# The first attention stage unrolled over its 64 units, with rounding in pairs, one layer norm for two, and three buffers for the projections

### What does this kernel compute?

```python
# x: (8, 128, 256), ctx: (8, 128, 256)
x = x + tanh(g_xattn[0]) * attn(layernorm(x), ctx, ...)
x = x + tanh(g_ffn[0]) * experts(layernorm(x), ...)
...
def attn(hidden_states, cond, ...):
    ln_out = _ln(hidden_states, ln_w, ln_b)
    q = _ln(_fp8_linear(ln_out, wq, wq_scale, q_in_scale))     # 16 heads
    k = _ln(_fp8_linear(ln_out, wk, wk_scale, k_in_scale))     # 8 groups
    v = _fp8_linear(ln_out, wv, wv_scale, v_in_scale)
    core = _gqa(q, k, v)
    qx = _ln(_fp8_linear(ln_out, wqx, wqx_scale, qx_in_scale))
    kx, vx = split(cond @ w_kv_x.T)
    xout = _gqa(qx, _ln(kx), vx)
    catq = _div_clamp_fp8(concatenate([core, xout]), proj_smooth)
    return einsum('bsi,oi->bso', catq, wproj) * (proj_in_scale * proj_w_scale)

def _fp8_linear(x, wq, w_scale, in_scale):
    xq = _div_clamp_fp8(x, in_scale)       # clip to +-448, bf16, then rounded to fp8
    return einsum('bsi,oi->bso', xq * in_scale, wq) * w_scale
```

### What does the change do?

`schedule` is now a plain loop over 64 units plus the drain, written out on every engine, so all waits are on constants. The two layer norms of the input are folded into one, with constants that carry both epsilons. The lags are new: norms and transposes both two units back, in VectorE's step ahead of the rounding and no longer at its end; `raw` has three buffers. Rounding of the outputs is done in pairs of units in place in `CAT` (three pair buffers), one lag later, and the second projection of a pair runs in one step. The preparation of the next batch is spread over single steps and writes to a second buffer of `XQ`; the context is read in place. The weights are loaded straight to where `WL` will stand, without staging buffers, and the transfers of the other batches come later in the queue.

```diff
-CONSTS = (-0.5, EPS, 0.5, 1.0 / DH, 0.25, 0.5, 1.0 / DM, 0.25)
+CONSTS = (-0.5, EPS, 0.5, 1.0 / DH, 0.25, 0.5, 1.0 / DM, 0.25,
+          0.5, (1.0 + EPS) / DM, 0.25 * (1.0 + EPS), EPS * EPS)
...
+        wraw = place("wraw", [P, G, KD, 768], F32, at=region1 + 4 * G * KD * 768)
...
-        raw = place("raw", [P, 2, 2, 384], F32)
+        raw = place("raw", [P, 3, 2, 384], F32)
...
-        stage = place("stage", [P, 3, 768], F32)
-        XQ = place("XQ", [P, 4, KD, P], F32R)
-        CT = place("CT", [P, KD, P], F32)
+        XQ = place("XQ", [P, 2, 4, KD, P], F32R)
         lnT = place("lnT", [P, KD, P], F32)
-        n12 = place("n12", [P, 2, DM], F32)
+        n2 = place("n2", [P, DM], F32)
         qy = place("qy", [P, 1024], BF16)
         qm = place("qm", [P, 1024], BF16)
-        cy = place("cy", [P, 2, 512], BF16)
-        cm = place("cm", [P, 512], BF16)
-        CAT = place("CAT", [P, 2, 4, P], BF16)
+        CAT = place("CAT", [P, 3, 2, 4, P], BF16)
+        cm = place("cm", [P, 1024], BF16)
...
-        LAG_NORM, LAG_T, LAG_S, LAG_EXP, LAG_PT, LAG_O, LAG_ROUND, LAG_F = 1, 2, 3, 4, 5, 6, 7, 8
-        def schedule(eng, step):
-            for g in range(G):
-                step(0, g, 0)
-            with eng.Fori(1, NB - 1) as b:
-                for g in range(G):
-                    step(b, g, 1)
-            for g in range(G):
-                step(NB - 1, g, 2)
-            for g in range(LAG_F):
-                step(NB, g, 3)
-        def unit(b, g, lag, kind):
-            if kind == 0 and g < lag or kind == 3 and g >= lag:
-                return None
-            ub = b if g >= lag else b - 1
-            return G * b + (g - lag), (g - lag) % G, ub
+        LAG_STATS, LAG_NORM, LAG_T, LAG_S, LAG_EXP, LAG_PT, LAG_O, LAG_ROUND, LAG_ADD, LAG_F = 1, 2, 2, 3, 4, 5, 6, 7, 8, 9
+        UNITS = NB * G
+        def schedule(step):
+            for n in range(UNITS + LAG_F):
+                step(n, lambda lag, n=n: n - lag if 0 <= n - lag < UNITS else None)
+        def pair_end(u):
+            return u if u is not None and u % 2 else None
+        FIRST_PREP = ("stats", 2), ("norm", 3), ("T", 4), ("scale0", 5), ("scale1", 5), ("clip", 6), ("and", 6), \
+            ("magic", 6), ("add", 6), ("finish0", 7), ("finish1", 7)
+        NEXT_PREP = ("stats", -4), ("norm", -3), ("T", -1), ("scale0", 0), ("scale1", 1), ("clip", 2), ("and", 3), \
+            ("magic", 4), ("add", 5), ("finish0", 6), ("finish1", 7)
+        def prep_at(n, name):
+            for c in range(1, NB):
+                if n == G * (c - 1) + dict(FIRST_PREP if c == 1 else NEXT_PREP)[name]:
+                    return c
+            return None
+        HIGH_AT = {0: 3, 1: 4, 2: 5, 3: 6, 4: 7}
+        LOW_AT = {0: 2, 1: 3, 2: 4, 3: 5, 4: 6, 5: 7}
+        TOKENS_AT = UNITS + 1
...
-            n = 0
             for g in range(G):
-                for k in range(KD):
-                    if n >= 3:
-                        sp.wait_ge(wh_done, n - 2)
-                        sp.wait_ge(wl_done, n - 2)
-                    sp.dma_start(stage[:, n % 3, 0:768], wqkv_in[:, g, k, :]).then_inc(stage_in[n % 3], 16)
-                    n += 1
+                if g == 0:
+                    for k in range(KD):
+                        sp.dma_start(wraw[:, g, k], wqkv_in[:, g, k, :]).then_inc(wraw_in[k], 16)
+                else:
+                    sp.dma_start(wraw[:, g], wqkv_in[:, g]).then_inc(wx_in[g], 16)
                 sp.dma_start(WX[:, g], wkvx_in[:, g]).then_inc(wx_in[g], 16)
-                if g == 0:
+                if g == 4:
                     sp.dma_start(X[:, 1:NB, :], x_in[1:NB].rearrange("b p d -> p b d")).then_inc(x_in_s[1], 16)
-                    sp.dma_start(CTXT[:, 1:NB], ctxT_in[:, 1:NB]).then_inc(ctx_in_s[1], 16)
+            sp.dma_start(CTXT[:, 1:NB], ctxT_in[:, 1:NB]).then_inc(ctx_in_s[1], 16)
...
-            def batch_rstd(c, j):
-                mean_rstd(2 * c + j, lambda i, m: lsm[:, j, i:i + m].unsqueeze(2),
-                          lambda i, m: lst[:, j, i:i + m].unsqueeze(2), 1, 1, ln_stats, ln_marks)
+            def batch_rstd(c):
+                mean_rstd(c, lambda i, m: lsm[:, i:i + m].unsqueeze(2), lambda i, m: lst[:, i:i + m].unsqueeze(2),
+                          1, 2, ln_stats, ln_marks, eps=11)
...
             def evacuate_projection(u, g):
-                wait(act, norm_done, u - 1)
-                wait(act, norm5_done, u - 1)
+                wait(act, norm_done, u - 2)
+                wait(act, norm5_done, u - 2)
                 wait(act, O_done, u - 6)
                 act.wait_ge(P_done, u + 1)
-                nc.scalar.activation(raw[:, g % 2], pP[:, :, 0:384], ACT.Identity)
+                nc.scalar.activation(raw[:, u % 3], pP[:, :, 0:384], ACT.Identity)
...
             def out_scale(u, g):
-                wait(act, cat_done, u - 1)
+                q = u // 2
+                wait(act, F_done, 2 * (q - 2))
                 act.wait_ge(O_done, u + 1)
                 for j in range(4):
-                    last = nc.scalar.activation(cy[:, g % 2, P * j:P * j + P], pO[:, j], ACT.Identity,
+                    last = nc.scalar.activation(CAT[:, q % 3, u % 2, j], pO[:, j], ACT.Identity,
                                                 scale=rsm[:, 4 * g + j:4 * g + j + 1])
                 last.then_inc(co_y, 1)
...
-            for n in range(KD):
-                split_high(n)
+            split_high(0)
             act.wait_ge(first_T_done, 1)
             prep_lnT(0)
+            split_high(1)
             act.wait_ge(qaff_done, 1)
             act.wait_ge(rsm_done, 1)
-            def step(b, g, kind):
-                if kind == 0 and g + 1 < G:
+            for n in range(KD, 3 * KD):
+                split_high(n)
+            def step(n, live):
+                u = live(LAG_O)
+                if u is not None:
+                    out_scale(u, u % G)
+                u = live(LAG_NORM)
+                if u is not None:
+                    normalise_last(u, u % G)
+                u = live(LAG_EXP)
+                if u is not None:
+                    exponentials(u, u % G)
+                u = live(LAG_PT)
+                if u is not None:
+                    evacuate_probs(u, u % G)
+                u = live(0)
+                if u is not None:
+                    evacuate_projection(u, u % G)
+                u = live(LAG_T)
+                if u is not None:
+                    evacuate_queries(u, u % G)
+                    c = prep_at(n, "T")
+                    if c is not None:
+                        prep_lnT(c)
+                    evacuate_keys(u, u % G)
+                if n in HIGH_AT:
                     for k in range(KD):
-                        split_high((g + 1) * KD + k)
-                ev, ex, o, t, pt = (unit(b, g, lag, kind) for lag in (0, LAG_EXP, LAG_O, LAG_T, LAG_PT))
-                if o:
-                    out_scale(o[0], o[1])
-                if ex:
-                    exponentials(ex[0], ex[1])
-                if pt:
-                    evacuate_probs(pt[0], pt[1])
-                if ev:
-                    evacuate_projection(ev[0], ev[1])
-                if t:
-                    evacuate_queries(t[0], t[1])
-                    if kind < 2 and g == 3:
-                        prep_lnT(b + 1)
-                    evacuate_keys(t[0], t[1])
-                hd = unit(b, g, LAG_NORM, kind)
-                if hd:
-                    normalise_last(hd[0], hd[1])
-                if kind == 3 and g == 2:
+                        split_high(KD * HIGH_AT[n] + k)
+                if n == TOKENS_AT + 2:
                     tokens_transposed(0, NT, Z["nt_raw"])
-            schedule(act, step)
+            schedule(step)
...
             def prep_stats(c):
-                wait(dve, n1_done, c)
-                dve.wait_ge(x_in_s[0 if isinstance(c, int) and c == 0 else 1], 16)
-                nc.vector.bn_stats(lst[:, 0], X[:, c, :]).then_inc(ln_stats, 1)
-            def prep_norm1(c):
-                dve.wait_ge(ln_rstd, 2 * c + 1)
-                nc.vector.tensor_scalar(n12[:, 0], X[:, c, :], lsm[:, 0, MEAN:MEAN + 1], lsm[:, 0, RSTD:RSTD + 1], ALU.subtract, ALU.mult)\
-                    .then_inc(n1_done, 1)
-                dve.wait_ge(n1_done, c + 1)
-                nc.vector.bn_stats(lst[:, 1], n12[:, 0]).then_inc(ln_stats, 1)
-            def prep_norm2(c):
-                dve.wait_ge(ln_rstd, 2 * c + 2)
-                nc.vector.tensor_scalar(n12[:, 1], n12[:, 0], lsm[:, 1, MEAN:MEAN + 1], lsm[:, 1, RSTD:RSTD + 1], ALU.subtract, ALU.mult)\
-                    .then_inc(n2_done, 1)
+                dve.wait_ge(x_in_s[min(c, 1)], 16)
+                nc.vector.bn_stats(lst[:, :], X[:, c, :]).then_inc(ln_stats, 1)
+            def prep_norm(c):
+                dve.wait_ge(ln_rstd, c + 1)
+                wait(dve, lnT_done, c)
```

(288 more changed lines are left out.)

34 lines of the change are left out of this document (18 added, 16 removed).

### What does the profiler show before the change?

The page is one execution under the profiler, slowest core; times in us unless marked ns, Lnnn a source line. Parts: engine busy times, 40 slices in busy tenths (PEclk is TensorE's granted clock), DMA queues, the critical chain, the costliest instruction groups (busy, mean ns, idle before and its releaser), DMA issues.

```text
span 735.7 us, 14927 instructions
## 1 busy us (share of the span) xinstructions
PE 637.5 (87%) x4361; PEld 570.7 (78%) x4361; DVE 531.0 (72%) x1690; ACT 496.6 (68%) x1562; POOL 320.2 (44%) x842
## 2 busy tenths in 40 slices
PE   0777999999999999999999986589999977369995
PEld 0666998998998988988979975468778867269995
DVE  4789999999999999999999896675455476500000
ACT  4499999998998998998999996543222255122221
POOL 2555654754754656646545551481010024541112
PEclk9999999999999999999999998789999999679999
DMA  8671000000000000000000420465000084174000
GB/s 278 161 217 38 1 2 1 0 0 0 0 0 0 0 0 0 0 0 0 0 0 2 159 94 1 151 227 182 1 0 1 1 338 163 58 193 150 14 16 18
DMA packets 18458, 45.38 MB, mean 62 GB/s; under 512 B 2631, under 2 KB 11411, under 8 KB 15985
## 3 DMA queue, kind: packets, MB, share of 16 engines
q1 hardware_dynamic: 16304, 39.63, 15.7%
q0 software_dynamic: 2112, 5.25, 2.9%
HBM read 40.13 MB, written 7.10 MB: 64 GB/s over the span
## 4 chain that ended last, share of the span: by engine, by line
DVE 30%; PE 28%; ACT 21%; issue 9%; POOL 8%; DMA 2%; DVEq 1%; POOLq 0%; SPq 0%; ACTq 0%
PE PS L1334 7%; ACT prob L536 7%; DVE st L842 7%; DVE nrm L849 6%; PE PS L1484 5%; PE PS L1352 5%; PE PS L1495 5%; POOL sm L429 3%; ACT cy L576 3%; DVE nmax L836 2%; ACT QT L544 2%; ACT KT L552 2%; ACT raw L529 2%; ACT WH L520 1%; DMA stage<-wqkv 1%
## 5 line engine op out<-in xcount | busy, mean ns | idle before, releaser
L415 POOL TENSOR_TENSOR sm<-st 128x6 f32<-128x6 f32 (+3 forms) x76 | 17.6, 232 | 290.1 <-DVE st L842 152.0
L1212 PE MATMUL PS<-WL,XQ 128*128 128x256 f32 (+1 forms) x512 | 128.0, 291 | 15.9 <-DVE CT L821 9.9
L1212 PE MATMUL PS<-WH,XQ 128*128 128x256 f32 (+1 forms) x512 | 121.9, 281 | 0.0
L1212 PEld LDWEIGHTS PS<-WL,XQ 128*128 128x128 f32 x512 | 98.8, 193 | 20.0 <-DVE CT L821 12.0
L536 ACT ACTIVATE prob<-PS,nmax 128x128 f32<-128x128 f32 x256 | 91.9, 390 | 23.4 <-DVE nmax L836 23.0
L429 POOL TENSOR_TENSOR sm<-sm,consts 128x6 f32<-128x6 f32 (+3 forms) x76 | 99.6, 1311 | 6.0
L1212 PEld LDWEIGHTS PS<-WH,XQ 128*128 128x128 f32 x512 | 99.2, 194 | 0.0
L849 DVE TENSOR_SCALAR nrm<-raw,sm 128x128 f32<-128x128 f32 x320 | 87.9, 342 | 7.3 <-POOL sm L429 5.9
L1240 PE MATMUL PS<-KT,QT 128*128 128x128 f32 x512 | 72.1, 285 | 15.6 <-ACT prob L536 14.5
L842 DVE BATCH_NORM_STATS2 st<-raw 128x6 f32<-128x128 f32 x384 | 80.0, 276 | 3.7 <-ACT V L530 3.7
L576 ACT ACTIVATE cy<-PS,rsm 128x128 bf16<-128x128 f32 x256 | 78.0, 457 | 4.3 <-PE PS L1254 4.2
(11 more groups left out here) (199 smaller groups left out, 1589.0 us busy)
## 6 DMA issues: line engine op xcount, KB each, us to landing
WI<-wiwo SPq DMA_DIRECT2D x8, 1024.0 KB, 8.5
WO<-wiwo SPq DMA_DIRECT2D x8, 1024.0 KB, 10.5
stage<-wqkv SPq DMA_DIRECT2D x16, 384.0 KB, 4.5
W<-w SPq DMA_DIRECT2D x3, 1408.0 KB, 7.3
WX<-wkvx SPq DMA_DIRECT2D x8, 256.0 KB, 4.8
WP<-wproj POOLq DMA_DIRECT2D x4, 512.0 KB, 7.0
ein<-zeros SPq DMA_DIRECT2D x16, 80.6 KB, 1.9
eres<-zeros SPq DMA_DIRECT2D x16, 80.0 KB, 1.9
```

The costliest lines, as they stand in the source:

```text
L1212: mm(pP[:, bank, a:a + w1 - w0], XQ[:, t, k], W[:, g, k, w0:w1], start=(k == 0 and W is WL), stop=(k == KD - 1 and W is WH))
```

### How long did it take before?

| | us |
|---|---|
| median of 3 runs (lowest, highest) | 741.25 (738.6, 743.15) |
| the profiled execution | 737.86 |
| its span, first to last instruction | 735.7 |
| mean granted TensorE clock | 0.961 of full speed |
| TensorE matmul busy | 637.5 (87%) |
| VectorE busy | 531.0 (72%) |
| ScalarE busy | 496.6 (68%) |
| GpSimd busy | 320.2 (44%) |

### What was expected?

Three engines were taken to share the bound, with TensorE's work of about 6.2 us per unit as the floor. From 741 us, less 15 (steady part) and 8 (start), plus 2 (drain), it forecast 720 us, between 706 and 732.

### What happened to the run time?

New time over old: 0.9481, so faster.

The new kernel takes 702.42 us (701.28 to 702.75, 4 runs) against 742.2 us for the kernel before (738.6 to 744.05, 4 runs): a ratio of 0.9481, with a 95% interval of 0.9448 to 0.9514.

What follows compares the result with a forecast made beforehand.

Steps and rivals of the forecast that it cites:

- 15 for the steady part: Steady units: 6.2 us per unit expected instead of about 6.45, 0.25 us off some 60 units, 15 us gained.
- 8 for the start: Start of the kernel: weights loaded in place, with the splits ahead of use, should give about 8 us.
- 2 for the drain: End of the kernel: the drain gets one step longer and pairs wait for each other, 1 to 2 us back.
- What held TensorE: Steady units: ScalarE waits 0.41 us each for maxima, behind statistics that VectorE reaches late because its step is full.
- the norms' wait: Steady units: norms of the unit two back no longer wait for GpSimd's chain; no size given.
- Relief of VectorE: VectorE in steady units: paired rounding saves 0.45 us per unit, one layer norm and no context copy about 0.14.
- TensorE's floor of 6.2 us per unit: Steady units: TensorE idles only 0.25 us per unit, so its work, about 6.2 us, is a floor the change keeps.

### Why the prediction had the direction right and the size wrong

The forecast was 720 us, between 706 and 732; the kernel took 702.42 us against 742.2 us before. **The main cause is the place of the head norms in VectorE's order.** With VectorE's rounding and preparation put back to about those of the kernel before, the kernel took 717.0 us with the norms of the unit two back early in the step, and 749.16 us with the norms of the unit one back at its end: 32.2 us for this one move, with three buffers for the projections in both. In the new kernel as it is, undoing the move alone cost 82 us (784.66 us). Not all of the 32.2 us is gain over the kernel before: writing the loop out had cost 8 us, and the steady part of the kernel of 749.16 us was slower than that by 8 us again. From the kernel before to the one that took 717.0 us it is 23.5 us net, the gains of the start and the drain included. The move was not tried in the kernel before by itself.

The forecast of 21 us was 15 for the steady part and 8 for the start, less 2 for the drain. In the profiled executions it was 21.8 us for the steady part, 10.5 for the start, and a gain of 3.9 where a loss of 2 had been put.

- *What held TensorE: that ScalarE waits 0.41 us per unit for the maxima because VectorE's step is full.* The wait was there, the reason was incomplete. It is this step of the argument that failed. VectorE was full (95.27% busy), but it also stood in a loop with GpSimd: statistics (1.25 us), GpSimd's chain up to the factors (3.3 us on average in the kernel before; its last operation, which serves ScalarE, ends at 3.6 us), norms (1.4 us), then the next statistics. With 0.1 us of hand-over on either side of GpSimd that sums to 6.1 us, beside a period of 6.41 us. One turn in the kernel before, 6.25 us long (timeline: start, duration, what):

```profile
231.17 1.25 DVE L842 BATCH_NORM_STATS2 st<-raw 128x6 f32<-128x128 f32 x6
...
232.59 0.20 POOL L415 TENSOR_TENSOR sm<-st 128x6 f32<-128x6 f32 x1 [4.28 <-DVE st L842]
...
234.66 1.32 POOL L429 TENSOR_TENSOR sm<-sm,consts 128x6 f32<-128x6 f32 x1
...
236.09 1.41 DVE L849 TENSOR_SCALAR nrm<-raw,sm 128x128 f32<-128x128 f32 x5 [0.32 <-POOL sm L429]
237.42 1.24 DVE L842 BATCH_NORM_STATS2 st<-raw 128x6 f32<-128x128 f32 x6
```

The trace of before showed only 1.3 us of waiting for GpSimd in 200 us, because VectorE had filled the gap with other work. But in six of the eight steps of a batch the norms started 0.11 or 0.12 us after GpSimd's last factor, the shortest distance that any of these traces has, though in three of the six VectorE had only just finished its own pass; with the norms two units back it is 2.3 us on average in the new kernel and 3.4 us in the one that took 717.0 us. The prediction named the norms' wait in half a sentence and gave it no term in the sum.

- *Relief of VectorE, 0.45 us per unit for pairs and 0.14 us for the layer norm, as the main gain.* Rounding in pairs is worth 8.3 us (710.72 us without it), spreading the preparation over two XQ buffers 5.7 us (708.1 us without), both together 14.6 us (717.0 us). That is close to the 15 us that the prediction gave the steady part, but by luck in part: VectorE was to fall to about 5.5 us busy per unit, and it fell from 6.11 only to 5.80 us. Rounding in pairs freed about 0.2 us and not 0.45. And it is a gain only once the loop is broken: with late norms, the kernel with the lighter VectorE took 784.66 us and the one with the heavier 749.16 us; GpSimd's chain was longer in the first, 4.9 against 3.9 us.
- *TensorE's floor of 6.2 us per unit, from 96.1% busy.* Wrong by 0.2 us. The new kernel runs at 6.02 us per unit with the same matmuls, busy 100%. The busy time of pipelined matmuls had covered short stalls: it read 6.16 us per unit before (96.1% of 6.41) and 6.02 after, for the same number of matmuls. The weight loads were the better measure, 87.5% of the time before and 94.1% after, or 5.61 and 5.66 us per unit: nearly constant work, so their share rises as stalls go. They leave 0.8 us per unit before, of which 0.39 us was gained, and 0.36 us after, which no run shows how to gain; the matmuls' busy time had left 0.25 us. The Trainium skill, Perfetto Trace Analysis, section Identifying the Most-Contended Engine, calls matmul busy time a poor measure of the distance to the roofline and asks for the busy share of the weight loads, and for the share of peak FLOPs, instead; on the weight loads this trace agrees. Over 55 periods the floor had excluded some 10 us of gain.
- *The start, 8 us, from weights loaded in place.* Up to the ninth unit 10.5 us were gained, but not mainly there. Moving the norms late in the new kernel with the old load put the ninth unit 5.9 us later, with the weights still loaded in place. Some 4 us (79.90 to 75.88 us) are left for the direct loads and the single layer norm together; these two were not tried apart. The size, 8 us forecast for 10.5, came near though most of the gain had another source.
- *The drain, 2 us longer.* It got 3.9 us shorter in spite of its extra step. Before, the chain there ran through the statistics, GpSimd's operations and the norms at 430 to 441 us. But with late norms and the old load in the otherwise new kernel the drain took 51.2 us, and 50.8 us with the norms early, against 54.4 us before and 53.8 us with the loop written out. So the norms' place and VectorE's load together explain at most 0.7 us of it (51.2 against 50.5 us in the new kernel), and the cause of the rest stays open.
- *The unrolling.* The prediction gave it no term. Alone it made the kernel slower, 748.53 us against 740.31 us beside it. Norms waited for GpSimd 6.9 us in 200 us in place of 1.3, and two of GpSimd's operations took 0.35 us each where they had taken 0.22 and 0.19. Why the written-out code meets these collisions more often stays open.

So the account is: the kernel before, 740.3 us; its loop written out, 748.5 us; the new kernel with late norms and about the old load of VectorE, 749.2 us; the norms moved, 717.0 us; pairs and spread preparation, 702.4 us. The second and third are level because gains of 4.8 us at the start and 2.7 us in the drain are offset by a steady part 8 us longer, whose cause was not sought. The share of each step holds for this order of steps.

### What carries over to other kernels?

When one engine produces statistics, a second one turns them into factors, and the first applies them, add up the whole round trip and set it beside the period, even if the wait that the profile shows is small. A better sign than the length of the wait is how often the first engine starts right after the second one ends. If the sum is close to the period, put the application one step later with one more buffer before lightening any engine: here a lighter VectorE inside the loop gained nothing (784.66 us against 749.16 us). Do not take TensorE's matmul busy time for a floor; the share of its weight loads showed more of the room there was.

### What did the runs show of the hardware?

GpSimd's small operations took longer beside certain passes of VectorE. In the run with late norms in the otherwise new kernel, GpSimd's L420 lasted 1.35 us, across VectorE's two-input passes L806 and L801 (timeline: start, duration, what):

```profile
260.81 1.35 POOL L420 TENSOR_TENSOR sm<-sm 128x6 f32<-128x6 f32 x1
260.81 0.68 DVE L806 TENSOR_TENSOR qy<-lnT,rsc 128x512 bf16<-128x512 f32 x1
...
261.41 0.68 DVE L801 TENSOR_TENSOR CAT<-CAT,cm 128x1024 bf16<-128x1024 bf16 x1
...
262.30 0.60 POOL L423 TENSOR_TENSOR sm<-sm,consts 128x18 f32<-128x18 f32 x1
```

In the new kernel the same two GpSimd operations stand beside the norms, which have one tensor input in fp32:

```profile
252.98 1.39 DVE L851 TENSOR_SCALAR nrm<-raw,sm 128x128 f32<-128x128 f32 x5
252.98 0.21 POOL L420 TENSOR_TENSOR sm<-sm 128x6 f32<-128x6 f32 x1
253.33 0.32 POOL L423 TENSOR_TENSOR sm<-sm,consts 128x18 f32<-128x18 f32 x1
```

From the start of L420 to the start of L423 it is 1.49 us in the first and 0.35 us in the second. The pattern is regular: in the six kernels with the new code, from 110 to 380 us, L420 took 0.20 to 0.21 us all 165 times that the maxima and then the norms ran beside it, and 1.34 to 1.35 us all nine times that the maxima and then a two-input pass of the preparation (L806, or the write to `XQ`) did. Over the steady part the chain takes 3.6 us in the kernel before, 4.9 us with late norms in the new one, and 4.5 us in the new kernel, where it has a whole step to run in and nobody waits for it. The Trainium skill, SBUF — State Buffer, section Who interferes with whom, states that the two engines share a port pair under an exclusive lock, taken among others by a VectorE operation with two SBUF inputs while GpSimd reads; this trace agrees with its numbers above. So where VectorE's passes lie changes how long GpSimd's chain is.
